# Strassen's seven products for the gate and up matmuls of two gated layers

### What does this kernel compute?

```python
res = h
h2 = rmsnorm(h, ln2_w)
mlp = silu(h2 @ gate_w.T) * (h2 @ up_w.T) @ down_w.T     # 512 -> 1792 -> 512
...
x = layernorm(x + res + mlp)
up = xt @ W_up.T                                          # 512 -> 1376 -> 512
gate = silu(xt @ W_gate.T)
y = gate * up @ W_down.T
...
x = layernorm(x + y)
```

### What does the change do?

Two feature tiles make a unit, and the gate and up products of a unit for 512 tokens are taken as a two by two block product: the output blocks are gate and up for two groups of 256 tokens, the inner dimension is cut into two halves of 256. It is done by Strassen's algorithm in the form with seven products: each product is 12 matmuls of 256 columns (two feature tiles, two inner blocks of 128, three matmuls each). GpSimd makes four sums of weight blocks a unit, VectorE makes four sums of token blocks a token half and stage, and five sums of products a unit. The seven products share three PSUM banks: some are accumulated onto a former product once VectorE has read it. ScalarE and VectorE split three weight blocks and four sums of weights a unit instead of two pairs of tiles. The weights of a unit come in one transfer of 1 MB and its down weights in one of 512 KB. The gated stages are written out instead of looped, and the buffers of the Mamba-2 layer are reused by the gated stages. The down product is as before, for two feature tiles at a time.

```diff
--- before.py
+++ after.py
...
+N_MLP, N_FFN = T_MLP // 2, -(-T_FFN // 2)
+
+STAGES = [(0, N_MLP, 0), (0, N_MLP, 1), (N_MLP, N_FFN, 0), (N_MLP, N_FFN, 1)]
+BASE = [0, N_MLP, 2 * N_MLP, 2 * N_MLP + N_FFN]
...
+        B_1, B_2, B_3 = bank[0], bank[1], bank[6]
...
+            def load_unit(u):
+
+                if u == 0:
+                    sp.wait_ge(y_rdy, CPH)
+                wait(sp, raw_lo_s, u)
+                wait(sp, sums, 4 * u)
+                sp.dma_start(raw[:, :, :, :, :], units[weight_of(u)]).then_inc(raw_in, 16)
...
+            def weight_sums(u):
+
+                def block(t, i):
+                    return t[:, i, :, :, :].rearrange("p f k q -> p (f k q)")
+
+                def total(i):
+                    return pair_raw[:, i // 2, i % 2, :, :].rearrange("p k q -> p (k q)")
+
+                pool.wait_ge(raw_in, 16 * (u + 1))
+                wait(pool, sum_lo_s[0], u)
+                wait(pool, sum_lo_s[1], u)
+                if u == 0:
+                    pool.wait_ge(plo, U0)
+                pool.tensor_tensor(total(S1), block(raw, A21), block(raw, A22), ALU.add).then_inc(sums, 1)
+                pool.wait_ge(sums, 4 * u + 1)
+                pool.tensor_tensor(total(S2), total(S1), block(raw, A11), ALU.subtract).then_inc(sums, 1)
+                pool.tensor_tensor(total(S3), block(raw, A11), block(raw, A21), ALU.subtract).then_inc(sums, 1)
+                pool.wait_ge(sums, 4 * u + 2)
+                pool.tensor_tensor(total(S4), block(raw, A12), total(S2), ALU.subtract).then_inc(sums, 1)
+
...
-            def gate_up(i, c, half):
-                pe.wait_ge(plo, i * 2 + (c + U0 + 1))
-
-                for j, (freed, signal) in enumerate(((silu_rdy, gate_ps), (g_rdy, up_ps))):
-                    if c == 0 and j == 0:
-                        pe.wait_ge(in_free, NHALF * IN_COUNT)
-                    elif c == 0:
-                        pe.wait_ge(bx_rdy, NCH)
-                    else:
-                        pe.wait_ge(freed, i * 2 + c)
-                    for k in range(KT):
-                        last = three(B_IN[j][:, :], pair_hi[:, c % 2, j, k, :], pair_lo[:, c % 2, j, k, :],
-                                     act_hi[:, half, k, :], act_lo[:, half, k, :], k == 0, k == KT - 1)
-                    last.then_inc(signal, 1)
-
-            def down(i, c, start, stop):
-                pe.wait_ge(dlo, i * 2 + (c + H + 1))
-                pe.wait_ge(g_lo_s, i * 2 + (c + 1))
+            def sum_hl(i, f, k):
+                return pair_hi[:, i // 2, i % 2, 2 * f + k, :], pair_lo[:, i // 2, i % 2, 2 * f + k, :]
+
+            def raw_hl(i, f, k):
+                return raw_hi[:, i, f, k, :], raw_lo[:, i, f, k, :]
+
+            def product(u, b, weights, which, m_hi, m_lo, k0, t, first):
+
+                tok = slice(t * QT, (t + 1) * QT)
+                for f in range(WIDTH[u]):
+                    for k in range(2):
+                        w_hi, w_lo = weights(which, f, k)
+                        last = three(b[:, f * QT:(f + 1) * QT], w_hi, w_lo, m_hi[:, k0 + k, tok], m_lo[:, k0 + k, tok],
+                                     first and f == 0 and k == 0, False, shared=True)
+                return last
+
+            def product1(u, half):
+                pe.wait_ge(raw_lo_s, u + 1)
+                wait(pe, silu1_rdy, u)
+                if u == 0:
+                    pe.wait_ge(in_free, NHALF * IN_COUNT)
+                product(u, B_1, raw_hl, A11, act_hi[:, half, :, :], act_lo[:, half, :, :], 0, 0, True).then_inc(p1_ps, 1)
+
+            def product6(u, half):
+                pe.wait_ge(sum_lo_s[0], u + 1)
+                wait(pe, c21_rdy, u)
+                if u == 0:
+                    pe.wait_ge(bx_rdy, NCH)
+                product(u, B_2, sum_hl, S2, t_hi[half], t_lo[half], 2, 1, True).then_inc(p6_ps, 1)
+
+            def product5(u, half):
+                wait(pe, c12_rdy, u)
+                if u == 0:
+                    pe.wait_ge(dec_exp, NCH)
+                product(u, B_3, sum_hl, S1, t_hi[half], t_lo[half], 0, 0, True).then_inc(p5_ps, 1)
+
+            def product7(u, half):
+                pe.wait_ge(sum_lo_s[1], u + 1)
+                pe.wait_ge(u2_rdy, u + 1)
+                product(u, B_2, sum_hl, S3, t_hi[half], t_lo[half], 0, 1, False).then_inc(p7_ps, 1)
+
+            def product2(u, half):
+                pe.wait_ge(p1_rdy, u + 1)
+                product(u, B_1, raw_hl, A12, act_hi[:, half, :, :], act_lo[:, half, :, :], 2, 0, False).then_inc(p2_ps, 1)
+
+            def product4(u, half):
+                pe.wait_ge(u3_rdy, u + 1)
+                product(u, B_2, raw_hl, A22, t_hi[half], t_lo[half], 2, 0, False).then_inc(p4_ps, 1)
+
+            def product3(u, half):
+                pe.wait_ge(c22_rdy, u + 1)
+                product(u, B_3, sum_hl, S4, act_hi[:, half, :, :], act_lo[:, half, :, :], 2, 1, False).then_inc(p3_ps, 1)
+
...
+                product1(u, half)
+                product6(u, half)
+                product5(u, half)
+                if u == 0:
+                    h2_t(NCH - 2)
+                    out_proj(NCH - 1)
+                product7(u, half)
+                product2(u, half)
+                product4(u, half)
+                product3(u, half)
...
+                if u:
+                    down(u - 1)
...
+            def round_raw(u):
+                act.wait_ge(raw_in, 16 * (u + 1))
+                wait(act, p4_ps, u)
+                wait(act, raw_lo_s, u)
+                if u == 0:
+                    act.wait_ge(s_ps, NCH)
+                    act.wait_ge(ce_rdy, NCH)
+                    act.wait_ge(bxt_ps, NCH)
+                act.activation(raw_hi[:, :, :, :, :].rearrange("p s f k q -> p (s f k q)"),
+                               raw[:, 0:3, :, :, :].rearrange("p s f k q -> p (s f k q)"), ACT.Copy).then_inc(raw_hi_s, 1)
+            def round_sums(u, part):
+                act.wait_ge(sums, 4 * u + 2 * part + 2)
+                wait(act, sum_lo_s[part], u)
+                if u == 0:
+                    act.wait_ge(in_ps, NHALF * IN_COUNT)
+                else:
+                    act.wait_ge((p5_ps, p3_ps)[part], u)
+                act.activation(pair_hi[:, part, :, :, :].rearrange("p j k f -> p (j k f)"),
+                               pair_raw[:, part, :, :, :].rearrange("p j k f -> p (j k f)"), ACT.Copy)\
+                    .then_inc(sum_hi_s[part], 1)
...
+            def token_sums(n, part):
+                def part_of(k, t):
+                    return xt[:, k:k + 2, t * QT + part * P:t * QT + (part + 1) * P]
+                b11, b12, b21, b22 = part_of(0, 0), part_of(0, 1), part_of(2, 0), part_of(2, 1)
+                done = 8 * n + 4 * part
+                for signal, rested in ((h2t_hi, h2t_lo),) if n < NHALF else ((lt_hi, lt_lo),):
+                    count = CPH * (n % NHALF) + part + 3
+                    dve.wait_ge(signal, count)
+                    dve.wait_ge(rested, count)
+                dve.tensor_tensor(b11, b12, b11, ALU.subtract).then_inc(t_step, 1)
+                dve.tensor_tensor(b12, b22, b12, ALU.subtract).then_inc(t_step, 1)
+                dve.wait_ge(t_step, done + 2)
+                dve.tensor_tensor(b22, b22, b11, ALU.subtract).then_inc(t_step, 1)
+                dve.wait_ge(t_step, done + 3)
+                dve.tensor_tensor(b21, b21, b22, ALU.subtract).then_inc(t_step, 1)
...
+            def sum_u2(u):
+                dve.wait_ge(p1_rdy, u + 1)
+                dve.wait_ge(p6_ps, u + 1)
+                wait(dve, c12_rdy, u)
+                dve.tensor_tensor(u2s[:, cols(u)], B_2[:, cols(u)], p1s[:, cols(u)], ALU.add).then_inc(u2_rdy, 1)
+            def sum_u3(u):
+                dve.wait_ge(p7_ps, u + 1)
+                wait(dve, c22_rdy, u)
+                dve.tensor_tensor(u3s[:, cols(u)], B_2[:, cols(u)], p1s[:, cols(u)], ALU.add).then_inc(u3_rdy, 1)
+            def sum_c22(u):
+                dve.wait_ge(p5_ps, u + 1)
+                dve.wait_ge(u3_rdy, u + 1)
+                wait(dve, g_lo_s, u)
+                dve.tensor_tensor(cu[:, 1, cols(u)], B_3[:, cols(u)], u3s[:, cols(u)], ALU.add).then_inc(c22_rdy, 1)
+            def sum_c21(u):
+                dve.wait_ge(p4_ps, u + 1)
+                dve.tensor_tensor(cu[:, 0, cols(u)], B_2[:, cols(u)], p1s[:, cols(u)], ALU.add).then_inc(c21_rdy, 1)
+            def sum_c12(u):
+                dve.wait_ge(p3_ps, u + 1)
+                dve.wait_ge(u2_rdy, u + 1)
+                wait(dve, g_rdy, u)
+                dve.tensor_tensor(sg[:, 1, cols(u)], B_3[:, cols(u)], u2s[:, cols(u)], ALU.add).then_inc(c12_rdy, 1)
+            def gate(u):
+                dve.wait_ge(silu1_rdy, u + 1)
+                dve.wait_ge(silu2_rdy, u + 1)
+                dve.wait_ge(c21_rdy, u + 1)
+                dve.tensor_tensor(cu[:, :, cols(u)], cu[:, :, cols(u)], sg[:, :, cols(u)], ALU.mult).then_inc(g_rdy, 1)
...
+            sums_rest(0, 1)
```

(225 more changed lines are left out.)

341 lines of the change are left out of this document (242 added, 99 removed).

### What does the profiler show before the change?

One profiled execution on the slowest core, in us unless ns is written; L12 is line 12 of the kernel. 1 busy time (PEld: TensorE's weight loads), 2 busy tenths in 40 slices (PEclk: granted clock), 3 DMA queues, 4 the chain that ended last, 5 costly groups with the idle time before them and its releaser, 6 DMA issues.

```text
span 589.3 us, 7295 instructions
## 1 busy us (share of the span) xinstructions
PE 565.0 (96%) x2452; PEld 448.8 (76%) x2452; DVE 309.2 (52%) x449; ACT 242.1 (41%) x406; POOL 114.0 (19%) x173
## 2 busy tenths in 40 slices
PE   5998997998999999999999999999999999999994
PEld 4886775665888888888888888888888888888883
DVE  3695788778644433443744335338533436543325
ACT  4687766653533333333334324333433333333322
POOL 5479684464210000000200000002000001100002
PEclk8899999998999999999999999999999999999998
DMA  8323211400033223322332232233223223332401
GB/s 265 110 73 103 95 36 37 144 1 18 3 106 107 80 81 107 107 78 82 108 108 78 83 107 90 72 107 107 90 72 107 92 71 105 107 91 70 143 0 71
DMA packets 20041, 51.71 MB, mean 88 GB/s; under 512 B 2865, under 2 KB 2865, under 8 KB 20017
## 3 DMA queue, kind: packets, MB, share of 16 engines
q1 hardware_dynamic: 20016, 51.41, 27.1%
HBM read 49.30 MB, written 2.10 MB: 87 GB/s over the span
## 4 chain that ended last, share of the span: by engine, by line
PE 85%; POOL 8%; issue 2%; DVE 2%; DMA 1%; ACT 1%; SPq 0%; POOLq 0%; DVEq 0%
PE bank L432 26%; PE bank L433 26%; PE bank L434 26%; PE bank L439 1%; POOL dv L344 1%; POOL dv L337 1%; PE bank L538 1%; PE bank L524 1%; DVE xbc L939 1%; POOL dv L343 1%; PE bank L534 1%; DMA resid<-in_x 1%; PE bank L543 1%; POOL r_hl L367 1%; PE bank L520 1%
## 5 line engine op out<-in xcount | busy, mean ns | idle before, releaser
L432 PE MATMUL bank<-act_hi,pair_hi 128*128 128x512 f32 (+1 forms) x492 | 198.4, 403 | 0.2 <-DVE act_lo L928 0.2
L433 PE MATMUL bank<-act_lo,pair_hi 128*128 128x512 f32 (+1 forms) x492 | 194.9, 396 | 0.0
L434 PE MATMUL bank<-act_hi,pair_lo 128*128 128x512 f32 (+1 forms) x492 | 194.8, 396 | 0.0
L1097 DVE TENSOR_TENSOR att<-bank,decay 128x512 f32<-128x512 f32 x50 | 34.6, 692 | 187.2 <-PE bank L434 180.9
L432 PEld LDWEIGHTS bank<-act_hi,pair_hi 128*128 128x128 f32 x492 | 93.6, 190 | 23.8 <-issue 2.6
L433 PEld LDWEIGHTS bank<-act_lo,pair_hi 128*128 128x128 f32 x492 | 93.7, 190 | 22.6 <-issue 1.1
L434 PEld LDWEIGHTS bank<-act_hi,pair_lo 128*128 128x128 f32 x492 | 93.6, 190 | 22.2
L677 ACT ACTIVATE pair_hi<-pair_raw 128x1024 fp32r<-128x1024 f32 x61 | 64.6, 1060 | 105.0 <-PE bank L434 105.0
L906 DVE TENSOR_TENSOR pair_lo<-pair_raw,pair_hi 128x1024 fp32r<-128x1024 f32 x61 | 77.6, 1272 | 26.4 <-ACT pair_hi L677 25.2
L412 POOL TENSOR_SCALAR rstd<-mv 128x1 f32<-128x1 f32 x16 | 3.6, 224 | 401.6 <-DVE mv L1122 401.3
L854 ACT ACTIVATE decay<-bank 128x512 f32<-128x512 f32 x50 | 30.0, 599 | 102.9 <-PE bank L434 102.9
(11 more groups left out here) (129 smaller groups left out, 640.7 us busy)
## 6 DMA issues: line engine op xcount, KB each, us to landing
pair_raw<-in_pairs SPq DMA_DIRECT2D x62, 512.0 KB, 3.3
down_raw<-in_downs SPq DMA_DIRECT2D x54, 256.0 KB, 2.9
resid<-in_x SPq DMA_DIRECT2D x8, 256.0 KB, 6.0
out<-resid SPq DMA_DIRECT2D x8, 256.0 KB, 2.5
ln_b<-in_ln SPq DMA_DIRECT2D x2, 256.0 KB, 4.7
cw<-in_conv_w SPq DMA_DIRECT2D x1, 12.0 KB, 6.3
cb<-in_conv_b SPq DMA_DIRECT2D x1, 3.0 KB, 5.8
dtb_b<-in_dt_bias SPq DMA_DIRECT2D x1, 2.0 KB, 5.5
```

The lines of the kernel that those rows point to most:

```text
L432: pe.matmul(dst, w_hi, m_hi, start=start, stop=False)
L433: pe.matmul(dst, w_hi, m_lo, start=False, stop=False)
L434: return pe.matmul(dst, w_lo, m_hi, start=False, stop=stop)
L1097: dve.tensor_tensor(gated, B_IN[1][:, :], gate_s, ALU.mult).then_inc(g_rdy, 1)
```

### What were the times without the change?

| what | value |
|---|---|
| median of 3 runs | 592.15 us (590.17 to 592.19) |
| span of the profiled execution | 589.3 us |
| TensorE matmul busy | 565.0 us, 96% |
| VectorE busy | 309.2 us, 52% |
| ScalarE busy | 242.1 us, 41% |
| GpSimd busy | 114.0 us, 19% |
| TensorE share of the chain that ended last | 85% |
| granted clock, 140 to 580 us | 0.99 to 1.00 |

### What was expected?

TensorE was taken to set the time in the gated stages. From 592 us, less 35 us saved, plus 10 us unit waits, 13 us stage changes and 2 us first gated stage, the forecast was 582 us, range 562 to 604.

### Faster or slower?

The kernel now needs 6.9% more time.

| | before | after |
|---|---|---|
| median time, us | 591.16 (4 runs) | 631.08 (4 runs, 630.74 to 632.83) |
| profiled span, us | 589.3 | 631.1 |
| TensorE busy | 565.0 us, 96% | 547.3 us, 87% |
| VectorE busy | 309.2 us | 480.0 us |
| GpSimd busy | 114.0 us | 264.9 us |

The ratio after to before is 1.0685, with a 95% interval of 1.0664 to 1.0706. TensorE has less to do, and the kernel is 40 us slower.

A forecast was written before the change was run, and what follows sets the result against it.

The forecast's parts named there:

- The saving: Gated stages: 15.4 us a unit instead of 16.8 us, 1.4 us saved for each of 25 units' worth, 35 us.
- A wait of 0.4 us in every unit: Every gated unit: overlap with GpSimd may stretch VectorE's work between units; charged 0.4 us a unit, 10 us.
- 7 us of work in 7.5 us: From a unit's last sum to the next unit's first: VectorE has some 7 us of work in about 7.5 us.
- The first gated stage: Start of the gated part: it needs token and weight sums, charged 2 us.
- The three stage changes: At three stage changes up to 16 us of VectorE joins, norms and token sums share the queue: 13 us.
- The rival: Gated units: GpSimd's sums stretch VectorE's passes by a third, VectorE limits at over 17 us a unit; 605 us; slower 0.23.
- a pass of 512 elements at 1.66 us: VectorE pass in the rows before the change, taken as a hint that overlap with GpSimd may stretch VectorE's work.

### Why was the prediction wrong?

The kernel went from 591.2 to 631.1 us, where 582 us was forecast with a range up to 604 us. A unit is two feature tiles with their seven products and one down product. "Lost" is what a stretch takes beyond its units at 15.38 us each; the whole gated part lost 77.8 us, where the forecast had charged 25 us. Step by step:

- **The saving was right.** The forecast was 15.4 us a unit and 35 us in all, from 84 products of 256 columns at half the cost of one of 512. The middle of the first stage runs at 15.38 us a unit with TensorE busy throughout, and the gated part at that rate would be 36.0 us shorter.
- **A wait of 0.4 us in every unit was charged, 10 us; in the middle of the first stage it is 0.** VectorE is busy for 11.5 us of 15.38 us there. Between the last sum of one unit and the first of the next the forecast saw 7 us of work in 7.5 us; the trace has 6.7 us in 7.7 us, and GpSimd's sums do not fall into it.
- **The first gated stage was priced at 2 us and cost 33.1 us.** The first product begins 19.1 us later than before, and the first two units lose 14.0 us. This is the worst step: it left next to nothing for the token sums, the weight sums and their splits, which stand in the same queues of VectorE and ScalarE as the Mamba-2 layer's last chunks. The last chunk's out projection began at 177.8 us instead of 158.7 us, and TensorE waited 7.2 and 7.9 us for the first two units' split weights. With weight sums and token passes both cut to one column 21.1 of the 33.1 us stay, so only part of this is tied to a cause.
- **The three stage changes were priced at 13 us and cost 41.0 us** (16.3 + 15.4 + 9.3, lost in the units behind each change). The forecast had up to 16 us of VectorE work in these queues. Beside GpSimd's weight sums, token sums of 0.42 us took 1.4 to 1.5 us, and they stand in front of the sum on which TensorE's next product waits: one such wait held TensorE for 6.7 us. With the weight sums cut to one column the three changes lost 20.8 us, with both cuts 11.9 us.
- **The clock after a wait was not priced.** Of the 55.0 us lost within the units, TensorE stood still for 40 us; in the other 15 us it worked more slowly, most of it at a lower granted clock. After the wait of 6.7 us products began 0.21 us apart instead of 0.12 us, at a granted clock of 0.50.
- **The end was not priced and cost 3.7 us.**
- **The rival named the right mechanism and the wrong place.** The forecast had taken a pass of 512 elements at 1.66 us as a hint of it; the same pass took 0.74 us where GpSimd left it alone. The rival had GpSimd stretch VectorE's passes until a unit takes over 17 us. In the middle of a stage the stretch fits into VectorE's spare time (one pass of 1,024 elements a unit at 1.47 instead of 1.22 us, and still 15.38 us a unit). Where the queue is full, at the changes, it goes straight to TensorE.

With the terms as measured, 77.8 us lost less 36.0 us saved is 41.8 us, the difference of the two profiled spans.

The kernel is slower because the work around the seven products fills VectorE's queue at the start and at each change of stage. The main cause that the runs isolate is GpSimd's weight sums, whose reads of SBUF slow VectorE's passes; the added token passes come second. With the weight sums cut to one column the kernel took 605.7 us, 25.4 us less. With fills that keep GpSimd busy nearly as long but read nothing it took 609.3 us, 21.8 us less, so the reads are most of the cost and not the wait for the result. With the token passes cut to one column it took 617.8 us, 13.3 us less, though three of the four narrow sums still took 0.8 to 0.9 us in the mean beside the weight sums. With both cut it took 593.5 us, 37.6 us less: that is nearly all of the 39.9 us by which the kernel had become slower, but not the 36.0 us that the products should have saved.

The trace shows the form of it: passes that read two SBUF operands stretch (a token sum from 417 to 1,118 ns in the mean), and passes that read PSUM and one SBUF operand do not (688 ns in the mean, many of them wholly beside a weight sum, and 692 ns in the kernel before). The Trainium skill, page "SBUF — State Buffer", section "Who interferes with whom", says that a VectorE instruction with two SBUF inputs contends with a GpSimd instruction that reads SBUF, not with one that only writes it; its section "SBUF: two separate sides" says that whichever of the two starts first has the shared port pair for its whole instruction, while the other is blocked. The runs agree: the fills set the token sums back to 416 ns, and a token sum of two elements that began behind a GpSimd pass took 1.67 us and ended with it.

What is left, about 39 us with both cut, is placed but not fully explained. Of it 21.1 us lie at the first gated stage, 11.9 us at the changes, where joins and norms stand in front of the first sum, 3.8 us at the end, and 2.2 us in units that take 15.48 us once the token side is cut. That the first split weights stand too late in the queues is only a small part: with their order changed the first product began 9.1 us earlier, the first two units lost 5.7 us more, and the kernel took 629.5 us, 1.6 us less. With this order and both cuts together it took 590.7 us, no faster than before (ratio 0.9997). The change also makes VectorE read the transposed tokens from an SBUF copy where it had read PSUM, and most of those passes rose from 0.69 to 1.5 us among the last chunks; what this copy costs alone was not tried.

### What carries over to other kernels?

Work that is taken from the bottleneck and given to engines with spare time must be looked at where these are fullest, at stage starts and changes, and not at their mean load. Of an added pass ask three things: where it stands in its queue, whether the bottleneck waits for what is behind it, and whether VectorE's two operands lie in SBUF while GpSimd reads there. Price a pass of the last kind at its own length plus what may be left of the GpSimd pass beside it: here 1.5 us for 0.42 us, and 2.3 us for 1.22 us.

### What did the hardware show that was not expected?

- What the stretch adds does not grow with VectorE's own work. Beside GpSimd's passes a pass of 1,024 elements took 2.3 us, sums of 256 elements 1.5 us and one of two elements 1.67 us; alone they took 1.22, 0.42 and 0.15 us. GpSimd is held too: its sums, 1.3 us alone, took up to 2.26 us beside VectorE's passes.
- Products of 256 columns, each with a weight load of its own, kept to 0.118 us over a whole unit (9.90 us for 84), half of 0.233 us for 512 columns.
- The granted clock fell around the longer waits: 0.74 in the mean of 500 to 520 us, with a wait of 8.4 us in it, and 1.00 in the next 20 us. In 160 to 180 us it was 0.74 and in 180 to 200 us 0.83, with waits of 7.2 and 7.9 us. The products right after a wait of 6.7 us began 0.21 us apart instead of 0.12 us, with a granted clock of 0.50 in 388.9 to 392.0 us, the lower of the two levels (1.2 GHz). So these waits cost more than their length.
